# P and v whole in f32 for the attention product of layer 0 and of the last two units

**Profile.** How to read it: one execution, slowest core, us unless ns; L and a number is a source line. 1 busy time by engine, 2 the same in 40 slices (tenths; PEclk the granted TensorE clock), 3 DMA queues, 4 the chain that set the end, 5 groups by cost and what they waited for, 6 DMA issues and landing times. The chain is left out here.

```text
span 113.9 us, 3983 instructions; the slowest of 8 cores (113.3 to 113.9 us)
## 1 busy us (share of the span) xinstructions
PE 100.0 (88%) x1412; PEld 80.4 (71%) x1412; DVE 105.1 (92%) x356; ACT 93.7 (82%) x255; POOL 85.3 (75%) x145
## 2 busy tenths in 40 slices
PE   5896889999997999999999999999999997699400
PEld 1444557976977797879798988888797976578300
DVE  5758897999999999999999999999999999989981
ACT  5467897989799998989898898989898987568720
POOL 6650698199999989798687999697999485596570
PEclk9999999999999999999999999999999999999995
DMA  3888100000000000000000000000000000000000
GB/s 82 147 155 270 44 0 6 3 9 0 0 3 6 0 0 6 0 6 0 0 9 3 0 6 0 6 0 0 0 6 0 6 3 3 6 0 0 0 3 0
DMA packets 1435, 2.23 MB, mean 20 GB/s; under 512 B 336, under 2 KB 1032, under 8 KB 1416
## 3 DMA queue, kind: packets, MB, share of 16 engines
q1 hardware_dynamic: 1336, 1.90, 7.2%
q10 hardware_dynamic: 80, 0.09, 0.2%
HBM read 1.99 MB, written 0.00 MB: 17 GB/s over the span
## 5 line engine op out<-in xcount | busy, mean ns | idle before, releaser
L401 POOL TENSOR_TENSOR probs<-expd,rsum_own 120x480 f32<-120x480 f32 (+1 forms) x36 | 32.5, 925 | 1.4
L412 POOL TENSOR_TENSOR rstd<-var_eps,minus_half 120x4 f32<-120x4 f32 (+1 forms) x18 | 17.2, 957 | 7.6 <-ACT var_eps L562 7.5
L514 ACT ACTIVATE y_hi<-y_ps 128x480 f16<-128x480 f32 (+1 forms) x36 | 18.5, 538 | 4.9 <-PE y_ps L941 3.4
L994 PE MATMUL s_ps<-y_lo,q_hi 128*128 128x80 f16 x198 | 21.4, 205 | 0.0
L994 PE MATMUL s_ps<-y_hi,q_hi 128*128 128x80 f16 x198 | 21.3, 205 | 0.0
L418 POOL TENSOR_SCALAR normed<-o_sb,neg_mean,rstd 120x128 f32<-120x128 f32 x44 | 19.3, 453 | 2.1 <-POOL rstd L412 2.1
L691 DVE TENSOR_TENSOR y_lo<-y_ps,y_hi 128x480 f16<-128x480 f32 (+1 forms) x32 | 18.3, 608 | 2.2 <-ACT y_hi L514 2.2
L734 DVE TENSOR_TENSOR pt_lo<-pt_ps,pt_hi 120x480 f16<-120x480 f32 (+3 forms) x25 | 19.6, 808 | 0.4 <-ACT pt_hi L540 0.2
L994 PEld LDWEIGHTS s_ps<-y_hi,q_hi 128*128 128x128 f16 x198 | 18.6, 102 | 1.4 <-ACT y_hi L514 0.9
L994 PEld LDWEIGHTS s_ps<-y_lo,q_hi 128*128 128x128 f16 x198 | 18.6, 102 | 0.4
L540 ACT ACTIVATE pt_hi<-pt_ps 120x480 f16<-120x480 f32 (+1 forms) x36 | 17.6, 556 | 0.0
(11 more groups left out here) (128 smaller groups left out, 297.8 us busy)
## 6 DMA issues: line engine op xcount, KB each, us to landing
w_in<-in_w SPq DMA_DIRECT2D x2, 256.0 KB, 7.1
x_t<-in_x SPq DMA_DIRECT2D x1, 420.0 KB, 7.4
x_t<-in_x SPq DMA_DIRECT2D x2, 120.0 KB, 3.8
x_t<-in_x SPq DMA_DIRECT2D x1, 240.0 KB, 5.7
read_out_in<-in_read_out SPq DMA_DIRECT2D x1, 180.5 KB, 7.6
w_qk_in<-in_w_qk SPq DMA_DIRECT2D x1, 128.0 KB, 2.5
w_vr_in<-in_w_vr SPq DMA_DIRECT2D x1, 128.0 KB, 3.5
x_t<-in_x ACTq DMA_DIRECT2D x1, 90.0 KB, 2.7
```

Source lines behind the costliest of these rows:

```text
L401: pool.tensor_tensor(probs[:, half * TILES:half * TILES + nt, :, :], expd[:, k % 2, own, :].rearrange("p a (s f) -> p a s f", s=1).to_broa ...
L412: pool.tensor_tensor(rstd[:, k % NORM_BUFS, 0:nt], var_eps[:, k % 2, 0:nt], minus_half[:, 0:nt], ALU.pow).then_inc(rstd_done, 1)
L514: act.activation(y_hi[:, h, 0:cols], y_ps[:, h * 512:h * 512 + cols], ACT.Copy).then_inc(y_hi_copied, 1)
L994: ins = pe.matmul(s_ps[:, t * H * F:(t + 1) * H * F], xs, y, start=(s == 0 and m == 0), stop=(s == SPT - 1 and m == len(parts) - 1))
```

**Timings so far.**

| | before |
|---|---|
| median of 3 runs | 116.96 us (116.88 to 117.42) |
| profiled execution | 115.63 us, span 113.9 us on its slowest core |
| granted TensorE clock, by core | 0.975 to 0.989 |
| VectorE busy | 105.1 us, 92% |
| TensorE matmul / weight load busy | 100.0 us, 88% / 80.4 us, 71% |
| ScalarE busy | 93.7 us, 82% |
| GpSimd busy | 85.3 us, 75% |

**Task.**

```python
q, k, v = (heads(Wq), heads(Wk), heads(Wv))
att = softmax(einsum('bhfd,bhgd->bhfg', q, k) / sqrt(no), axis=-1)
o = einsum('bhfg,bhgd->bhfd', att, v)
o = relu(o.reshape(Bx, Fx, H * no) + einsum('bfi,oi->bfo', x, Wr))
o = (o - mean(o)) * rsqrt(var(o) + LN_EPS) * lnw + lnb      # per row; three layers
y = sigmoid(o.reshape(B, -1) @ Wf.T + bf)
```

**Patch.** In layer 0 and in the last two units ScalarE copies v and P once, in f32, and the attention product is one f32 product per tile and head. In layer 0 the second half of P is copied by VectorE. The tiles from the third on of units 0, 1 and 2 are normalised by VectorE (one tile, two and two). The remainders of P and v are left out for these units, and the waits on them with them.

```diff
+        def whole(k):
+            return layer(k) == 0 or k >= UNITS - 2
+        def pt_b_by_dve(k):
+            return whole(k) and layer(k) == 0
+        def dve_norms(k):
+            return 2 if k < 3 else tiles(k)
...
             def apply_norm(k):        # GpSimd
-                for t in range(tiles(k)):
+                for t in range(dve_norms(k)):
...
             def copy_v_hi(k):         # ScalarE
-                act.activation(v_hi[:, k % 2, 0:tiles(k), :], vr_view(0, k), ACT.Copy, scale=1.0 / P_SCALE)\
+                to = v_whole if whole(k) else v_hi
+                act.activation(to[:, k % 2, 0:tiles(k), :], vr_view(0, k), ACT.Copy, scale=1.0 / P_SCALE)\
...
             def copy_pt_hi(k, half):  # ScalarE
+                if half == 1 and pt_b_by_dve(k):
+                    return
...
             def copy_v_lo(k):         # VectorE
+                if whole(k):
+                    return
...
             def copy_pt_lo(k, first, end):   # VectorE
+                if whole(k):
+                    if end == 2 and pt_b_by_dve(k):
+                        dve.wait_ge(pt_ready[1], k + 1)
+                        dve.tensor_copy(pt_whole[:, k % 2, nt:2 * nt, :], pt_view(k)[:, 1, :, :]).then_inc(pt_hi_copied[1], 1)
+                    return
...
+            def apply_norm(k):        # VectorE, in slot k + 4, ahead of the v remainder
+                dve.wait_ge(rstd_done, k + 1)
+                for t in range(dve_norms(k), tiles(k)):
+                    ins = dve.tensor_scalar(normed[:, stream(k), t, :], o_sb[:, k % 2, t, :], mean_var[:, k % NORM_BUFS, t, 0:1],
+                                            rstd[:, k % NORM_BUFS, t:t + 1], ALU.subtract, ALU.mult)
+                ins.then_inc(dve_normed_done, 1)
...
             def transpose_probs(k):   # TensorE
-                        pe.wait_ge(pt_lo_copied, 2 * k)
+                        pt_taken(pe, k - 1)
...
             def attend(k):            # TensorE
-                    for p, v in ((pt_hi, v_hi), (pt_hi, v_lo), (pt_lo, v_hi)):
-                        ins = pe.matmul(vr_banks(k)[:, at:at + HD], p[:, k % 2, a, :], v[:, k % 2, t, d], start=False, stop=True, skip_group_check=True)
+                    if whole(k):
+                        ins = pe.matmul(vr_banks(k)[0:P, at:at + HD], pt_whole[:, k % 2, a, :], v_whole[:, k % 2, t, d],
+                                        start=False, stop=True, skip_group_check=True)
+                    else:
+                        for p, v in ((pt_hi, v_hi), (pt_hi, v_lo), (pt_lo, v_hi)):
+                            ins = pe.matmul(vr_banks(k)[:, at:at + HD], p[:, k % 2, a, :], v[:, k % 2, t, d],
+                                            start=False, stop=True, skip_group_check=True)
```

More of the change, by code:

```diff
@@ L103, in build @@
         probs = sb("probs", [P, TH, SPT, F])
+        v_whole = sb("v_whole", [P, 2, TILES, D])
+        pt_whole = sb("pt_whole", [P, 2, TH, P])
         pt_hi = sb("pt_hi", [P, 2, TH, WIDE], f16)
@@ L190, in build @@
         normed_done = sem("normed_done")
+        dve_normed_done = sem("dve_normed_done")
         weighed_done = sem("weighed_done")
@@ L232, in loaded_once, with dves_to, in_parts, pt_taken @@
             return k < 3
+        def whole(k):
[4 more added lines that the diff above has]
+            return 2 if k < 3 else tiles(k)
+        def dves_to(k):
+            return sum(dve_norms(n) < tiles(n) for n in range(k + 1))
+        def in_parts(k):
+            return sum(not whole(n) for n in range(k + 1))
+        def pt_taken(engine, k):
+            if whole(k):
+                for copied in pt_hi_copied:
+                    engine.wait_ge(copied, k + 1)
+            else:
+                engine.wait_ge(pt_lo_copied, 2 * in_parts(k))
         def at_once(k):
@@ L407, in inverse_deviation @@
                 nt = tiles(k)
+                if exists(k - NORM_BUFS) and dve_norms(k - NORM_BUFS) < tiles(k - NORM_BUFS):
+                    pool.wait_ge(dve_normed_done, dves_to(k - NORM_BUFS))
                 if exists(k - NORM_BUFS) and last_layer(k - NORM_BUFS):
@@ L531, in copy_v_hi @@
                 act.wait_ge(vr_ready, k + 1)
-                act.activation(v_hi[:, k % 2, 0:tiles(k), :], vr_view(0, k), ACT.Copy, scale=1.0 / P_SCALE)\
+                to = v_whole if whole(k) else v_hi
+                act.activation(to[:, k % 2, 0:tiles(k), :], vr_view(0, k), ACT.Copy, scale=1.0 / P_SCALE)\
                     .then_inc(v_hi_copied, 1)
             def copy_pt_hi(k, half):
+                if half == 1 and pt_b_by_dve(k):
+                    return
                 nt = tiles(k)
                 act.wait_ge(pt_ready[half], k + 1)
-                if k == 0:
+                if in_parts(k) == 1:
                     act.wait_ge(pt_padded, 2)
-                act.activation(pt_hi[:, k % 2, half * nt:(half + 1) * nt, 0:P],
+                to = pt_whole if whole(k) else pt_hi
+                act.activation(to[:, k % 2, half * nt:(half + 1) * nt, 0:P],
                                pt_view(k)[:, half, :, :], ACT.Copy)\
@@ L554, in relu @@
                         act.wait_ge(normed_done, k - 1)
+                        if dve_norms(k - 2) < tiles(k - 2):
+                            act.wait_ge(dve_normed_done, dves_to(k - 2))
                 act.activation(o_sb[:, k % 2, of, :], vr_view(1, k)[:, of, :], ACT.Relu).then_inc(relu_done, 1)
@@ L756, in moments @@
                     dve.wait_ge(normed_done, k - NORM_BUFS + 1)
+                    if dve_norms(k - NORM_BUFS) < tiles(k - NORM_BUFS):
+                        dve.wait_ge(dve_normed_done, dves_to(k - NORM_BUFS))
                 for t in range(nt):
@@ L792, in slot @@
                     a_low(0)
+                if exists(k - 4) and dve_norms(k - 4) < tiles(k - 4):
+                    apply_norm(k - 4)
                 if exists(two) and k < UNITS:
@@ L908, in transpose_input @@
                 pe.wait_ge(normed_done, k - STREAMS + 1)
+                if dve_norms(k - STREAMS) < tiles(k - STREAMS):
+                    pe.wait_ge(dve_normed_done, dves_to(k - STREAMS))
                 if k == STREAMS:
@@ L1013, in attend @@
                 pe.wait_ge(v_hi_copied, k + 1)
-                pe.wait_ge(v_lo_copied, k + 1)
+                if not whole(k):
+                    pe.wait_ge(v_lo_copied, in_parts(k))
                 for a in range(2 * nt):
@@ L1017, in attend @@
                         pe.wait_ge(pt_hi_copied[a // nt], k + 1)
-                        pe.wait_ge(pt_lo_copied, 2 * k + (2 if at_once(k) else a // nt + 1))
+                        if not whole(k):
+                            pe.wait_ge(pt_lo_copied, 2 * in_parts(k) - (0 if at_once(k) else 1 - a // nt))
                     t, h = a // H, a % H
```

**Forecast.** VectorE was taken to pace layer 0 before and TensorE after, leaving layer 0 about even, and VectorE to bound the tail; 116.96 less the tail's 1.0 gave 116.0 us, range 113.6 to 117.9.

**Outcome.** Change in run time: +4.0%.

| | before | after |
|---|---|---|
| median of 4 runs each, measured together | 116.92 us (115.66 to 117.42) | 121.13 us (120.55 to 121.61) |
| ratio | | 1.0403, 95% interval 1.033 to 1.0475 |
| profiled execution | 115.63 us, span 113.9 us | 121.02 us, span 119.3 us |
| VectorE busy, profiled core | 105.1 us, 92% | 101.2 us, 85% |
| TensorE matmul / weight load busy | 100.0 / 80.4 us | 105.4 / 87.7 us |

A forecast was written before the change was run, and what follows sets the result against it.

The forecast's parts named there:

- the tail: End of the kernel: about 3 us of v and P remainders leave VectorE, so it ends about 1.0 us earlier.
- The product's price: TensorE's attention products: 0.2 us per f32 product if the weight load sets the pace (likelier), 0.11 us if the stream does.
- branch at 0.11 us: Layer 0, if the f32 products run at 0.11 us: 2 us more gained, time near 113.7 us.
- TensorE's room: Slots of layer 0: TensorE's own 4.3 to 4.7 us, with 0.9 more, becomes 5.2 to 5.6 us; about even.
- VectorE's relief: Layer 0, paced by VectorE: about 1.3 us less work per four-tile unit, less 0.28 us per tile it now normalises.
- The way to the other side: Layer-weight slots of layer 0: f32 products at 0.2 us add 1.5 to 2 us, about 117.8 us; slower overall 0.30.

**Why the prediction was wrong.**

It forecast 116.0 us (113.6 to 117.9), faster by 0.8%; the measured time is 121.13 us, slower by 4%.

**The main cause.** An f32 attention product costs TensorE more than the three f16 products that it replaces: 1.63 us for four tiles against 0.70 us, and TensorE then paces layer 0. Two stretches show it: layer 0, from the start of VectorE's maxima of the scores of unit 2 to that of unit 9, and the tail, from the maxima of unit 17, the last, to the reciprocal that ends the sigmoid. With the change layer 0 grew from 37.08 to 40.12 us and the tail from 12.15 to 12.73 us. With the change complete but three f16 products (of the f16 parts alone, the remainders left out) in place of each f32 one, layer 0 fell to 36.76 us and the tail to 11.94 us. With the last two units put back and the change left in layer 0, that stretch stayed at 40.12 us.

**The product's price was right.** The prediction held 0.2 us per f32 product the likelier, set by loading the weights and not by the 64 columns streamed; it is 0.20 us. An f32 product is two records; with 64 moving columns they come 0.10 us apart, with 128 they came 0.11 us apart. So at 64 columns the stream alone does not set the pace; that the load does fits (the records at 0.11 us load 128 weight columns, those at 0.10 us 120), but no run varied the weights alone. The Trainium skill, "TensorE: Matmul & The Clock Gate", section "LDWEIGHTS (loading the stationary operand)", has the load go by the columns of the weights, columns / 1.2 ns; for 120 columns that is an estimate of 100 ns a load, and the spacing of the f32 records agrees. The f16 products do not follow it: with 128 weight columns they come 0.029 us apart. The prediction's branch at 0.11 us has a slip: 116.0 less its 2 us is 114.0 us, not 113.7.

**The step that failed first: TensorE's room.** The prediction took TensorE's own work in a slot of layer 0 as 4.3 to 4.7 us and concluded that 0.9 us more, 5.2 to 5.6 us a slot, would leave layer 0 about even. That held for two slots, which took 5.4 and 5.3 us of TensorE after the change. In the two before them TensorE makes the next layers' weights, 0.9 to 1.0 us more, and they took 5.8 and 6.2 us; in the last three it already does layer 1's scores and keys, with three products each in place of two. Four units add 0.93 us and the two of three tiles about 0.7 us, 5.1 us in all. Of that 3.0 us became time; the other 2.1 us, by difference, fell into gaps in which TensorE had waited (its recorded idle time in the stretch went from 1.0 to 0.06 us, and ends of matmuls, which the profile models, hide the rest). The chain of waits after the change holds nothing but TensorE from 17 to 45 us.

**The second: VectorE's relief.** The prediction had VectorE pace the slots of layer 0. It was busy for 36.4 us of the 37.1 before, but TensorE was for 36.1, ScalarE for 34.5 and GpSimd for 31.6 us. With three f16 products again and all tiles normalised by GpSimd, 6.4 us less of VectorE's instructions in that stretch brought 0.84 us, and GpSimd stood in the chain of waits up to 35.6 us. Giving VectorE five of the tiles took 0.5 us of that back (36.76 against 36.24 us): they took 0.6 us each on average, where the prediction had 0.28. With the f32 product in place they cost nothing: GpSimd taking them back left the stretch at 40.12 us.

**The third: the tail.** Taking 3 us of remainders from VectorE was to end the tail 1.0 us earlier. It ended 0.6 us later. VectorE had looked like the limit because it hardly stopped, but GpSimd's last powers (of the deviations) ended just ahead of it, at 110.26 us, against VectorE's last scaling from 110.42 us: a faster VectorE alone had about 0.2 us to win. GpSimd's chain starts with unit 15's variance, and ScalarE takes that behind the output of unit 16, which the f32 products delay. The variance came 0.64 us later behind the last maxima, GpSimd's last power 0.73 us, and VectorE waited 1.86 us for that output. Even with three f16 products, where the last power came only 0.07 us earlier than before, the tail gained only 0.2 us. The prediction followed the last unit's own data and not the fixed order of ScalarE and GpSimd.

**The way to the other side** that was named, f32 products lengthening the slots with layer weights, pointed to the right engine, but was sized at 1.5 to 2 us beside a tail that gains. Layer 0 lost 3.0 us beside a tail that loses, and the slots with layer weights have only 0.9 us of it: from each unit's maxima to the next unit's, the last three of the seven slots, with layer 1's scores and keys, lost 1.8 us, and the prediction had not named them. About 0.6 us of the measured 4.2 us lies behind the last reciprocal, in the write of the output, and was not traced to the change; that part stays open.

**What to carry to other kernels.**

Where work moves from one engine to another, add up every slot of the receiving engine, from the spacing of its starts, and not the two that happen to be on view: an engine 90% busy is not the only one at the limit when three others stand at 75 to 88%. Replacing three f16 products by one f32 product saves instructions and remainders, but halving the moving columns did not halve its price here: 0.20 us against 0.087 for the three. In a tail with fixed program orders, follow what each engine's next instruction stands behind, and not only the last unit's data.

**What the runs showed that was not expected.**

VectorE's five normalisations of a tile took from 0.33 to 1.03 us each. The timelines of the kernel after, VectorE and GpSimd:

```profile
34.66 1.48 DVE L810 TENSOR_SCALAR normed<-o_sb,mean_var,rstd 120x128 f32<-120x128 f32 x2
40.11 1.06 DVE L810 TENSOR_SCALAR normed<-o_sb,mean_var,rstd 120x128 f32<-120x128 f32 x2
```

```profile
34.12 1.95 POOL L430 TENSOR_TENSOR probs<-expd,rsum_own 120x480 f32<-120x480 f32 x2 [0.17 <-POOL rsum_own L418]
...
39.48 1.62 POOL L430 TENSOR_TENSOR probs<-expd,rsum_own 120x360 f32<-120x360 f32 x2
```

Both pairs of normalisations end 0.07 us behind GpSimd's pair of products (36.14 against 36.07, 41.17 against 41.10 us), as if the last part of each had to wait until GpSimd was done; 0.07 us is less than the shortest of them took whole. The Trainium skill, "SBUF — State Buffer", section "SBUF: two separate sides", says that VectorE's two-port modes and GpSimd share a pair of ports under a lock that is held for a whole instruction, and that the other blocks. These two places fit that; whether the normalisations run in such a mode no run here shows, and none timed them without GpSimd at work.
